# Graph convolution and top-1 feed-forward: gather by fp32r matmuls, edge weight applied in the bucket sums

## What was changed

The support is stored as two parts side by side, 512 columns: a high part rounded to fp32r and the rest, which GpSimd subtracts. The one-hots of the gather and the window become fp32r tiles, and each product is made of two fp32r matmuls that add into the same PSUM columns. ScalarE evicts 512 columns at a time without a scale. The weights of a row's four edges travel at the end of the row (1032 elements instead of 1028), and the bucket stage builds each one-hot as (row == code) * weight, in four instructions a row tile where one was. The diff leaves out the branch for edges that don't fit a window, the new semaphore and changed views of type.

```diff
--- before.py
+++ after.py
@@ -66,7 +66,7 @@
     CROWS = PL * P
     CSLOTS = CROWS * K4
     CW = PL * K4
-    MW = K4 * D + K4
+    MW = K4 * D + 2 * K4
     BPL = 5
     BCAP = BPL * P
     FLOOR = BCAP - P
@@ -103,7 +103,7 @@
     assert QUADS == 4 and NE % 2 == 0 and TRASH * XW % (P * BUF_PARTS * BUF_RUN) == 0
 
     acc0 = nc.dram_tensor("acc0", (ACCROWS, D), f32).ap()
-    support_dram = nc.dram_tensor("support_dram", (SUPROWS, D), f32).ap()
+    support_dram = nc.dram_tensor("support_dram", (SUPROWS, 2 * D), f32).ap()
     bounce = nc.dram_tensor("bounce", (BLOCKS * BCAP, MW), f32).ap()
     buf = nc.dram_tensor("buf", (TRASH, XW), f32).ap()
 
@@ -176,7 +176,8 @@
         dstR = sb_in(front_low, "dstR", [P, TC, P])
         wR = sb_in(front_low, "wR", [P, TC, P])
         xin = sb_in(front_low, "xin", [P, 2 * GB, D])
-        sout = sb_in(front_low, "sout", [P, 2 * GB, D])
+        sout = sb_in(front_low, "sout", [P, 2 * GB, 2 * D], f32r)
+        swhole = sb_in(front_low, "swhole", [P, 2, D])
         front_low.close()
         front_mid = ExitStack()
         tmp_f = sb_in(front_mid, "tmp_f", [P, TILES])
...
@@ -243,10 +245,9 @@
         at16 = sb_in(chunk, "at16", [P, 2, CT, CW], bf16)
         fld = sb_in(chunk, "fld", [P, 2, 5, CT, CW], bf16)
         dstc = sb_in(chunk, "dstc", [P, 4, CW], bf16)
-        wcol = sb_in(chunk, "wcol", [P, 4, CW])
         put = sb_in(chunk, "put", [P, 4, PL], u32)
-        oht = sb_in(chunk, "oht", [P, 2, CW, P])
-        win = sb_in(chunk, "win", [P, 4, D])
+        oht = sb_in(chunk, "oht", [P, 2, CW, P], f32r)
+        win = sb_in(chunk, "win", [P, 4, 2 * D], f32r)
         chunk.close()
         graph.close()
 
...
@@ -653,6 +655,16 @@
             pool.tensor_copy(last_h[:, :], ident[:, P - 1:P]).then_inc(s_const, 1)
 
 
+            def support_low(it):
+                for h in range(2):
+                    for j in range(GB):
+                        n = it * BU + h * GB + j
+                        pool.wait_ge(s_high, n + 1)
+                        at = h * GB + j
+                        pool.tensor_tensor(out=sout[:, at, D:2 * D], in0=swhole[:, at % 2, :], in1=sout[:, at, 0:D].bitcast(f32),
+                                           op=ALU.subtract).then_inc(s_S, 1)
+            turns(pool, SWEEPS, support_low)
+
             def add_rows(col, rows, done):
 
                 pool.sem_inc(s_taken, 1)
...
@@ -983,9 +995,11 @@
                     since(dve, g_sent[k], it * (16 * PL))
                     out5 = ps[:, 0, 0:5 * CW].rearrange("p (n c) -> p n c", n=5)
                     nc.vector.tensor_copy(dstc[:, k, :], out5[:, 0, :])
-                    nc.vector.tensor_copy(msg[:, k * PL:(k + 1) * PL, K4 * D:MW], out5[:, 1, :].rearrange("p (r k) -> p r k", r=PL))
+                    rows = msg[:, k * PL:(k + 1) * PL, :]
+                    nc.vector.tensor_copy(rows[:, :, K4 * D:K4 * D + K4], out5[:, 1, :].rearrange("p (r k) -> p r k", r=PL))
                     nc.vector.tensor_copy(put[:, k, :], place[:, bass.ds(s * PL, PL)])
-                    nc.vector.tensor_reduce(wcol[:, k, :], out5[:, 2:5, :].rearrange("p n c -> p c n"), AX.X, ALU.add).then_inc(g_fld, 1)
+                    nc.vector.tensor_reduce(rows[:, :, K4 * D + K4:MW], out5[:, 2:5, :].rearrange("p n (r k) -> p r k n", r=PL),
+                                            AX.X, ALU.add).then_inc(g_fld, 1)
 
                 dve.wait_ge(s_S, BLOCKS)
                 for i in range(2):
@@ -1035,12 +1049,13 @@
                         for j in range(BPL):
                             slot = i % 2 * BPL + j
                             dve.wait_ge(h_row[slot], (it * (BU // 2) + i // 2) * 16 + 16)
-                            nc.vector.tensor_scalar(codes[:, i % 2, j, :], msg[:, slot, K4 * D:MW], 1.0,
+                            nc.vector.tensor_scalar(codes[:, i % 2, j, :], msg[:, slot, K4 * D:K4 * D + K4], 1.0,
                                                     used[:, bass.ds(b, 1), j], ALU.add, ALU.mult).then_inc(v_code, 1)
                             dve.wait_ge(v_code, b * BPL + j + 1)
-                            nc.vector.tensor_tensor(oh2(slot), iota_1[:, :].rearrange("p (a m) -> p a m", a=1).to_broadcast([P, K4, P]),
-                                                    codes[:, i % 2, j, :].rearrange("p (k a) -> p k a", a=1).to_broadcast([P, K4, P]),
-                                                    ALU.is_equal).then_inc(h_oh, 1)
+                            for k in range(K4):
+                                done = nc.vector.tensor_scalar(oh2(slot)[:, k, :], iota_1[:, :], codes[:, i % 2, j, k:k + 1],
+                                                               msg[:, slot, K4 * D + K4 + k:K4 * D + K4 + k + 1], ALU.is_equal, ALU.mult)
+                            done.then_inc(h_oh, 1)
                         if i % GB == 1:
                             dve.wait_ge(s_ld[i // GB], it * 16 + 16)
                             if last and i // GB == 1:
@@ -1298,8 +1313,11 @@
                 act.wait_ge(s_sp, n + 1)
                 if j == 0:
                     since(act, s_st[h], g2 * 16)
-                    act.sem_inc(a_taken, 1)
-                nc.scalar.activation(sout[:, h * GB + j, :], ps[:, 6, 0:D], ACT.Copy).then_inc(s_S, 1)
+
+                since(act, s_S, n - 1)
+                act.sem_inc(a_taken, 1)
+                nc.scalar.activation(sout[:, h * GB + j, 0:D], ps[:, 6, 0:D], ACT.Copy)
+                nc.scalar.activation(swhole[:, (h * GB + j) % 2, :], ps[:, 6, 0:D], ACT.Copy).then_inc(s_high, 1)
 
             normed(0, 0, 0, 0)
 
@@ -1343,22 +1361,18 @@
             act.wait_ge(s_tables, 1)
             is_local = act.value_load(flag_i[0:1, 0:1], min_val=0, max_val=1)
             with act.If(is_local > 0):
-                def weigh(it):
+                def evict(it):
                     for k in range(CU):
                         s = it * CU + k
-                        for i in range(CW):
-                            if i % 2 == 0:
-                                act.wait_ge(g_m, s * (CW // 2) + i // 2 + 1)
-                            to = msg[:, k * PL + i // K4, i % K4 * D:(i % K4 + 1) * D]
-                            done = nc.scalar.activation(to, ps[:, 5 + i // 2 % 2, i % 2 * D:(i % 2 + 1) * D], ACT.Copy,
-                                                        scale=wcol[:, k, i:i + 1])
-                            if i % 2:
-                                done.then_inc(g_msg, 1)
-                turns(act, CITER, weigh)
+                        for pair in range(CW // 2):
+                            act.wait_ge(g_m, s * (CW // 2) + pair + 1)
+                            nc.scalar.activation(msg[:, k * PL + pair // 2, pair % 2 * 2 * D:(pair % 2 + 1) * 2 * D],
+                                                 ps[:, 5 + pair % 2, :], ACT.Copy).then_inc(g_msg, 1)
+                turns(act, CITER, evict)
             with act.Else():
                 with act.Fori(0, TILES) as s:
                     act.wait_ge(u_m, s + 1)
-                    nc.scalar.activation(umsg[:, 0, :], ps[:, 4, 0:D], ACT.Copy).then_inc(u_msg, 1)
+                    nc.scalar.activation(umsg[:, :], ps[:, 4, 0:D], ACT.Copy).then_inc(u_msg, 1)
                 act.nop()
 
 
@@ -1520,7 +1534,7 @@
             def x_times_w(n, r):
                 pe.wait_ge(s_xts, n + 1)
 
-                since(pe, s_S, n)
+                since(pe, s_high, n)
                 for k in range(KD):
                     done = nc.tensor.matmul(ps[:, 6, 0:D], xTs[:, r * KD + k, :], Ws[:, k, :], start=k == 0, stop=k == KD - 1)
                 done.then_inc(s_sp, 1)
@@ -1589,8 +1603,9 @@
 
                         since(pe, g_msg, s * (CW // 2) + pair - 1)
                         for i in range(2):
-                            done = nc.tensor.matmul(ps[:, 5 + pair % 2, i * D:(i + 1) * D], oht[:, k % 2, pair * 2 + i, :], win[:, k, :],
-                                                    start=True, stop=True)
+                            for part in range(2):
+                                done = nc.tensor.matmul(ps[:, 5 + pair % 2, i * D:(i + 1) * D], oht[:, k % 2, pair * 2 + i, :],
+                                                        win[:, k, part * D:(part + 1) * D], start=part == 0, stop=part == 1)
                         done.then_inc(g_m, 1)
 
                 permute(0, 0)
...
```

More of the change, by code:

```diff
@@ L201, in bass_gnn_then_top1_ffn @@
         idxd = sb_in(graph, "idxd", [P, 1], u32)
-        umsg = sb_in(graph, "umsg", [P, 2, D])
+        umsg = sb_in(graph, "umsg", [P, D])
+        urows = sb_in(graph, "urows", [P, 2 * D], f32r)
         ueq = sb_in(graph, "ueq", [P, 2, P])
@@ L329, in bass_gnn_then_top1_ffn @@
         s_sp = sem("s_sp")
+        s_high = sem("s_high")
         s_S = sem("s_S")
@@ L480, in _ @@
             sp.wait_ge(s_const, 1)
-            sp.dma_start(support_dram[BLOCKS * P:SUPROWS, :], zero[:, 0:D]).then_inc(s_sup, 16)
```

(12 more changed lines are left out.)

## The computation

```python
def gnn(x, W, edge_row, edge_col, edge_val):
    support = x @ W
    msgs = support[edge_col] * edge_val[:, None]
    return segment_sum(msgs, edge_row, num_segments=12500)

x = x + gnn(layernorm(x), L0_gnn_W, src, dst, edge_weight)     # dst is sorted
x = x + ffn(layernorm(x)[None], ...)[0]   # softmax gate, 8 experts, top 1, capacity factor 1.25, relu FFN 256-1024-256
```

## Baseline

| what | value |
|---|---|
| time, median of 3 | 3286.76 us |
| the profiled execution's own time, and its span | 3289.18 us, 3287.4 us |
| busy in the span: TensorE, VectorE, GpSimd, ScalarE | 89%, 65%, 42%, 40% |
| message stage (scatter to `bounce`) | from about 510 to 1535 us |
| bucket stage | from about 1545 to 2400 us |
| granted TensorE clock, mean | 0.936 |
| bytes written to and read from HBM | 362.12 MB, 335.76 MB |

### Its profile

One profiled execution on the slowest core, in us unless ns is written; L12 is line 12 of the kernel. 1 busy time (PEld: TensorE's weight loads), 2 busy tenths in 40 slices (PEclk: granted clock), 3 DMA queues, 4 the chain that ended last, 5 costly groups with the idle time before them and its releaser, 6 DMA issues.

```text
span 3287.4 us, 61044 instructions
## 1 busy us (share of the span) xinstructions
PE 2933.7 (89%) x18931; PEld 2496.0 (76%) x18932; DVE 2137.7 (65%) x4638; ACT 1317.0 (40%) x3069; POOL 1369.2 (42%) x1267
## 2 busy tenths in 40 slices
PE   6567778999999999997999999999977688988987
PEld 5556666777777777776888888888866577878886
DVE  7979996555555555554555555555555478777775
ACT  1234345777777777774000000000056444444442
POOL 1000003555555555555666666666636434132223
PEclk9889999999999999998999999999955699999998
DMA  9962214666666666666988888888761222121211
GB/s 323 403 238 90 78 67 184 234 234 233 233 233 234 233 233 233 233 234 259 372 283 266 267 264 265 259 268 263 257 221 65 90 72 79 66 69 33 72 66 35
DMA packets 277510, 644.63 MB, mean 196 GB/s; under 512 B 44619, under 2 KB 139868, under 8 KB 277327
## 3 DMA queue, kind: packets, MB, share of 16 engines
q0 software_dynamic: 145920, 468.04, 40.0%
q1 hardware_dynamic: 131407, 174.46, 15.4%
HBM read 335.76 MB, written 362.12 MB: 212 GB/s over the span
## 4 chain that ended last, share of the span: by engine, by line
PE 65%; DVE 7%; ACT 5%; issue 5%; DVEq 1%; DMA 1%; POOL 0%; ACTq 0%; POOLq 0%; SPq 0%
PE ps L1624 26%; PE ps L1592 20%; PE ps L1727 9%; PE ps L1714 5%; ACT msg L1353 4%; PE ps L1582 3%; DVE hT L1225 3%; PE ps L1571 2%; DVE stats L782 1%; PE ps L1660 0%; PE ps L1693 0%; DVEq L1221 0%; DMA fin_rows<-buf 0%; PE ps L1676 0%; ACT hT L1438 0%
## 5 line engine op out<-in xcount | busy, mean ns | idle before, releaser
L671 POOL DMA_INDIRECT bounce<-msg,put x448 | 512.4, 1144 | 1011.0 <-ACT msg L1353 926.9
L1592 PE MATMUL ps<-win,oht 128*128 128x256 f32 x3584 | 886.5, 390 | 16.0 <-ACT msg L1353 2.5
L1353 ACT ACTIVATE msg<-ps,wcol 128x256 f32<-128x256 f32 x1792 | 751.1, 470 | 284.1 <-PE ps L1592 272.6
L1624 PE MATMUL ps<-msg 128*128 128x256 f32 x3920 | 848.8, 380 | 15.3 <-DVE msg L1041 15.3
L1624 PEld LDWEIGHTS ps<-msg 128*128 128x128 f32 x3920 | 746.5, 190 | 117.7 <-DVE msg L1041 15.7
L1592 PEld LDWEIGHTS ps<-win,oht 128*128 128x128 f32 x3584 | 629.0, 190 | 193.9 <-ACT msg L1353 97.8
L689 POOL DMA_INDIRECT msg<-bounce,take_ring x490 | 533.2, 1088 | 313.3 <-issue 296.8
L1005 DVE TENSOR_SCALAR oht<-ps,iota_p 128x512 f32<-128x512 f32 x448 | 305.4, 745 | 385.4 <-PE ps L1582 385.4
L1275 ACT ACTIVATE sd<-ve 128x7 f32<-128x7 f32 x28 | 5.9, 209 | 901.6 <-DVE ve L787 901.6
L1727 PE MATMUL ps<-w2p,hT 128*128 128x256 f32 x2304 | 303.1, 293 | 54.8 <-DVE hT L1225 54.4
L1041 DVE TENSOR_TENSOR msg<-iota,codes 128x512 f32<-128x512 f32 x490 | 340.3, 694 | 17.9 <-DVE codes L1038 1.2
(11 more groups left out here) (220 smaller groups left out, 3037.8 us busy)
## 6 DMA issues: line engine op xcount, KB each, us to landing
bounce<-zero SPq DMA_DIRECT2D x13, 3598.0 KB, 33.7
buf<-zero SPq DMA_DIRECT2D x13, 1280.0 KB, 14.6
fin_rows<-buf SPq DMA_DIRECT2D x32, 520.0 KB, 3.7
win<-support_dram SPq DMA_DIRECT2D x112, 128.0 KB, 2.8
support_dram<-sout SPq DMA_DIRECT2D x14, 896.0 KB, 4.1
xin<-in_x_dram SPq DMA_DIRECT2D x13, 896.0 KB, 5.1
xr<-in_x_dram SPq DMA_DIRECT2D x13, 896.0 KB, 18.9
out_dram<-xr SPq DMA_DIRECT2D x13, 896.0 KB
```

What stands on the lines that cost most here:

```text
L671: pool.indirect_dma_start(out=bounce, out_offset=bass.IndirectOffsetOnAxis(ap=put[:, k, r:r + 1], axis=0), in_=msg[:, k * PL + r, :], in_o ...
L1353: done = nc.scalar.activation(to, ps[:, 5 + i // 2 % 2, i % 2 * D:(i % 2 + 1) * D], ACT.Copy, scale=wcol[:, k, i:i + 1])
L1592: done = nc.tensor.matmul(ps[:, 5 + pair % 2, i * D:(i + 1) * D], oht[:, k % 2, pair * 2 + i, :], win[:, k, :], start=True, stop=True)
L1624: done = nc.tensor.matmul(ps[:, i % 2, 0:D], oh2(slot)[:, k, :], msg[:, slot, k * D:(k + 1) * D], start=j == 0 and k == 0, stop=j == BPL - ...
```

## Timing with the edit

The kernel now needs 8.7% less time.

The changed kernel takes 3002.62 us (median of 4 runs, 3000.94 to 3003.81) where the kernel before takes 3287.57 beside it: a ratio of 0.913, 95% interval 0.912 to 0.915. The profiled execution's span is 3001.2 us.

What follows compares the result with a forecast made beforehand. The prediction took TensorE's float32 products to bound the message stage, with four interlocking resources at 5.5 to 6 us a chunk afterwards. It summed 3287 - 235 (message stage) + 10 (sort stage) = 3062 us, range 2995 to 3145.

Steps and rivals of the forecast that it cites:

- The main cause: Message stage: TensorE sets the pace at 9.1 us a chunk, 7.9 us of it the sixteen float32 products.
- The size of the new matmul: Message stage, TensorE: an fp32r matmul of 256 columns takes 0.131 us, two a product, so the products take 4.2 us.
- The size of the eviction: Message stage, ScalarE: eight evictions of 512 columns a chunk at about 0.69 us each, 5.5 us.
- the allowance for interlock: Message stage: resources at 5.5 to 6 us interlock, so a chunk is estimated at 7.0 us, 235 us saved.
- four resources: Message stage, a chunk: TensorE 5.4 us, ScalarE 5.5, GpSimd 5.8, DMA engines 5.6 plus about 0.3.
- The sort stage: Sort stage: subtractions on GpSimd, a second ScalarE copy and twice the store cost 10 us, a guess.
- TensorE's own work: Message stage: after the change TensorE needs 5.4 us a chunk, 4.2 for products and 1.2 for all else.
- the movement of data: Message stage: DMA engines are busy 5.6 us a chunk, and the wider window adds about 0.3.
- The bucket stage: Bucket stage: float32 matmuls stay, and VectorE's four instructions a tile instead of one should fit beside TensorE.
- The way to slower: Message stage: TensorE gaps bring half clock, at most 10.8 us a chunk, 3490 us; slower by over 0.2% had chance 0.04.

## Looking back

### Why the prediction was right in its direction and range, and where it missed

The time was forecast at 3062 us within 2995 to 3145; it is 3002.6, inside, near the low end. The gain of 285 us was forecast as 225.

**The main cause: the float32 products were the pace of the message stage.** The forecast said that TensorE holds a chunk of 1792 edges at 9.1 us, 7.9 of them in the sixteen products. That the products are the pace is shown. With the fp32r matmuls alone the kernel took 3097.9 us instead of 3288.3, 7.18 us a chunk; with the wide evictions alone 3237.8 us, 8.61 us a chunk, with TensorE busy in every microsecond of it. Both together took 3002.6 us and 6.33 us a chunk. So the matmuls carry 190 of the 285 us by themselves, the evictions 50, and 45 come from having both. The 7.9 us was TensorE's busy time and read a little too high as work: at the 0.445 us of a product in an unbroken run of them, sixteen take 7.1 us, all else 1.4 us instead of the 1.2 assumed, and the last 0.6 of the 9.1 us are waits for evictions, of which the wide evictions alone took away 0.5.

**The size of the new matmul.** It was taken as 0.131 us from the feed-forward layers. Eight back to back took 1.00 us in the chain of waits, 0.125 each, against 1.78 us for four float32 products, 0.445 each. A product in two fp32r parts costs 0.25 us, 56% of the float32 one. The Trainium skill, "FP8 and Floating Point Precision", section "TensorE Precision Notes", says that full float32 goes through the array in four passes; the trace agrees roughly, 0.445 to 0.125 is a factor of 3.6.

**The size of the eviction.** It was taken as 0.69 us for 512 columns, from an activation of the feed-forward layers that reads a bias of a value for each partition. The plain copy took 0.595 us, and ScalarE's work a chunk fell from 6.7 to 4.35 us (275.0 us for 506 evictions, eight a chunk), not to the 5.5 forecast.

**The step that failed: the allowance for interlock.** The forecast put four resources at 5.5 to 6 us a chunk and, since they wait for one another, took 7.0 us, about a microsecond on top. Measured is 6.33, so that term was 0.67 us too large, 112 x 0.67 = 75 us. The sort stage and the rest took 23 us more than before where 10 were forecast, which leaves about 60 us by which the forecast lies too high. The chain of waits shows why. TensorE's own work was forecast at 5.4 us a chunk and is that: 32 matmuls of 0.125 us, and 1.43 us for permuting and spreading the edge fields. Two evictions of 0.61 us stand between its instructions, but eight of the 32 matmuls run beside them, so the waits add only 0.9 us. VectorE and GpSimd work beside TensorE and are not in the chain.

**What holds the stage now are two limits at nearly the same height.** One is the hand-over on two PSUM banks: with a third bank the waits of TensorE's matmuls for evictions, 26.3 of 400 us, were gone. The other is the movement of data, which the forecast put at 5.9 us a chunk: the DMA share is 0.96 at 357 GB/s, 0.96 x 6.33 = 6.1 us. With a third bank the kernel took 2997.0 us, just 5.7 less, because VectorE then waited for scatters to land. With the window load also halved the chunk fell to 5.94 us and the time by another 34.6, to 2962.4 us. Whether it is bytes in general, the time a scatter takes to land, or something particular to the window loads was not tried apart; the share fell to 0.92 in that run.

**The sort stage was mis-sized too, 20 us instead of 10.** The forecast guessed 10 us for the subtractions on GpSimd, the second copy on ScalarE and the double store together. Without the subtractions the kernel took 2996.1 us, 6.5 less, and the comparison on VectorE that builds a chunk's one-hot of buckets (ohb) and runs beside them took 0.866 us again instead of 0.934. Without the second copy as well it took 2980.7 us, another 15.4 less. The copy stands in ScalarE's fixed order ahead of its eviction of the next chunk's bucket starts (start_h), for which VectorE's multiplication (prod) waits: the idle time before that multiplication between 220 and 480 us fell from 28.4 to 15.4 us. With the subtractions alone left out TensorE waited for the copy too, 4.1 us in that stretch, before it could write the same PSUM bank again; the two effects were not tried apart. ScalarE was busy 121 of these 260 us in the changed kernel, so an engine less than half busy cost time by its order. The double store is left with 1.6 us of the stage's length, less than the 3.4 us by which that length differs between two runs with the same sort stage. The Trainium skill, "GPSIMD Engine Reference", section "Specifications", says that GpSimd shares its SBUF interfaces with VectorE, and names instructions with two SBUF inputs among those that contend; ohb is one, and the trace agrees, with 0.07 us on the mean of one.

**The bucket stage kept its pace, as forecast.** Four instructions a row tile instead of one raised VectorE from 287 to 407 us busy in 500, and TensorE is busy in all of them before and after.

**The way to slower did not come about.** It was a granted clock of half speed once TensorE has gaps in the message stage. In the changed kernel the granted clock is 1.00 from 600 to 1200 us, the 2.4 GHz level, with TensorE busy 561 of 600 us; in routing it is 0.50, the 1.2 GHz level, before and after the change.

### What to carry to other kernels

Read the pace of the stage, not the busy share: a product split into two fp32r parts took 0.25 us where float32 took 0.445, but the wide evictions, worth 50 us while the matmuls were long, were worth 95 once these were short. When several resources come to lie within 10% of one another, add to the work of each only the waits that its own chain shows, and take the highest sum, rather than an allowance on all: here 5.4 and 0.9 us for TensorE, against 6.1 us for the data. And count a new copy by its place in an engine's order: 98 copies of 0.39 us on an engine under half busy cost 15 us, because what VectorE, the busiest engine there, and TensorE wait for stood behind them.

### What the runs showed of the hardware that was not expected

A scale that is read for each partition makes an eviction dearer: 256 columns took 470 ns with it and 379 without (the copies into sout), 91 ns more. The Trainium skill, "ScalarE: Activation LUTs", section "What ACT_TABLE_LOAD costs", gives about 93 ns for each operand of one value a partition; the trace agrees.

GpSimd's fetches in the bucket stage became shorter, though each row is 16 bytes longer: 1088 ns on the mean before, 997 after. They follow the form of the one-hots on VectorE, one tensor_tensor or four tensor_scalar: 1077 ns with the former put back and the longer rows kept, 1000 with the latter and the wide evictions in the kernel before. The group of instructions over the whole run, with the fp32r matmuls alone:

```profile
L701 POOL DMA_INDIRECT msg<-bounce,take_ring x490 | 527.8, 1077 | 318.8 <-issue 316.1 <-PE ps L1643 2.8
```

And with the wide evictions alone:

```profile
L688 POOL DMA_INDIRECT msg<-bounce,take_ring x490 | 490.0, 1000 | 356.2 <-issue 351.0 <-PE ps L1622 5.1
```

In both kernels TensorE held that stage, so nothing was gained from it.

The stage at 357 GB/s is not the most that the core moved: from 120 to 180 us, with large fills, the changed kernel's windows show 406 GB/s at a share of 1.03. The Trainium skill, "DMA: Bandwidth & Descriptors", section "Where 436 GB/s comes from", says that for transfers between HBM and SBUF the HBM side binds at about 358 GB/s. The message stage lies at that number, but the fills lie above it, so the measurement decides: with this one core running, 358 GB/s was no ceiling.
